# A four-stage MoE and RNN kernel: the first chunk's projections in float32, with one routing for all chunks

**Profiler page.** How to read it: one execution, slowest core, us unless ns; L and a number is a source line. 1 busy time by engine, 2 the same in 40 slices (tenths; PEclk the granted TensorE clock), 3 DMA queues, 4 the chain that set the end, 5 groups by cost and what they waited for, 6 DMA issues and landing times.

```text
span 237.8 us, 7574 instructions; the slowest of 8 cores (231.4 to 237.8 us)
## 1 busy us (share of the span) xinstructions
PE 226.5 (95%) x3069; PEld 201.7 (85%) x3069; DVE 113.2 (48%) x468; ACT 110.3 (46%) x646; POOL 17.2 (7%) x24
## 2 busy tenths in 40 slices
PE   7689579999999999999999999999999999999996
PEld 4679469999888888888888888888888888888885
DVE  0398986664545545454554446455534222222221
ACT  2566355425455554455655445456534333333331
POOL 2345750000000000000000000000000000000000
PEclk9999955799999999999999999999999999999999
DMA  6993000004500000043000000100000010000010
GB/s 101 321 347 130 4 0 0 1 3 128 232 3 4 1 3 3 3 66 157 4 1 3 3 3 1 47 3 4 0 4 3 0 47 3 3 0 4 4 33 14
DMA packets 5127, 10.04 MB, mean 42 GB/s; under 512 B 818, under 2 KB 2276, under 8 KB 4708
## 3 DMA queue, kind: packets, MB, share of 16 engines
q1 hardware_dynamic: 4948, 9.47, 12.8%
q10 hardware_dynamic: 144, 0.09, 0.2%
HBM read 8.48 MB, written 1.07 MB: 40 GB/s over the span
## 4 chain that ended last, share of the span: by engine, by line
PE 89%; DVE 5%; DMA 3%; issue 1%; SPq 1%; ACT 0%; DVEq 0%
PE up L399 38%; PE rec L399 32%; PE acc L399 17%; DMA w_raw<-w_in 3%; PE spare L399 1%; SPq L352 1%; DVE w_lo L810 1%; DVE hit L857 1%; DVE hit L855 1%; DVE big L880 0%; DVE second L861 0%; DVE comb L868 0%; DVE hs L948 0%; DVE hs_lo L966 0%; ACT w_hi L658 0%
## 5 line engine op out<-in xcount | busy, mean ns | idle before, releaser
L1008 DVE TENSOR_TENSOR state_parts<-spare,state_parts 128x8 f16<-128x8 f32 x255 | 42.4, 166 | 103.9 <-ACT spare L739 103.9
L739 ACT ACTIVATE spare<-rec 128x8 f32<-128x8 f32 x256 | 41.5, 162 | 97.2 <-PE rec L399 97.2
L399 PE MATMUL rec<-state_parts,wh_hi 128*128 128x8 f16 (+1 forms) x1036 | 65.4, 169 | 0.1
L399 PE MATMUL rec<-state_parts,wh_lo 128*128 128x4 f16 x1020 | 64.5, 168 | 0.0
L399 PEld LDWEIGHTS rec<-state_parts,wh_lo 128*128 128x128 f16 x1020 | 42.2, 96 | 20.6
L399 PE MATMUL up<-ones 128*128 128x256 f32 x233 | 47.1, 307 | 0.0
L733 ACT ACTIVATE state_parts<-rec 128x8 f16<-128x8 f32 x255 | 44.0, 172 | 1.9 <-PE rec L399 1.9
L399 PEld LDWEIGHTS rec<-state_parts,wh_hi 128*128 128x128 f16 x1036 | 42.7, 96 | 0.3 <-issue 0.3
L399 PE MATMUL up<-x_hi,w_hi 128*128 128x256 f32 x128 | 33.9, 327 | 2.8 <-ACT w_hi L658 2.8
L399 PE MATMUL up<-x_lo,w_hi 128*128 128x256 f32 x128 | 32.8, 319 | 0.0
L399 PEld LDWEIGHTS up<-ones 128*128 128x128 f32 x233 | 32.7, 188 | 0.0
(11 more groups left out here) (103 smaller groups left out, 184.1 us busy)
## 6 DMA issues: line engine op xcount, KB each, us to landing
w_raw<-w_in SPq DMA_DIRECT2D x14, 256.0 KB, 8.9
gate_bc<-scratch SPq DMA_DIRECT2D x3, 1024.0 KB, 6.4
x<-x_in SPq DMA_DIRECT2D x4, 256.0 KB, 8.1
out<-x SPq DMA_DIRECT2D x6, 128.0 KB, 2.3
w_raw<-w_in SPq DMA_DIRECT2D x2, 128.0 KB, 6.4
small<-s_in SPq DMA_DIRECT2D x1, 256.0 KB, 11.1
out<-x SPq DMA_DIRECT2D x2, 96.0 KB, 1.8
small<-s_in ACTq DMA_DIRECT2D x1, 92.0 KB, 6.6
```

What stands on the lines that cost most here:

```text
L399: return pe.matmul(dst, w, v, start=start, stop=stop, skip_group_check=True)
L739: act.activation(state(t), z(t), ACT.Tanh, scale=1.0 / Z_SCALE).then_inc(h_done, 1)
L1008: dve.tensor_tensor(low_part(t), state(t), high_part(t), ALU.subtract).then_inc(h_lo_done, 1)
```

**Starting point.**

| what | before |
|---|---|
| median of 3 runs | 239.62 us (238.92 to 240.87) |
| the profiled execution's own time | 239.66 us |
| its span, slowest core (core 0) | 237.8 us (all: 231.4 to 237.8) |
| granted TensorE clock, cores 0 to 7 | 0.971 0.949 0.971 0.983 0.949 0.949 0.950 0.969 |
| busy of the span: PE, PEld, DVE, ACT, POOL | 226.5, 201.7, 113.2, 110.3, 17.2 us |
| HBM read and written | 8.48 and 1.07 MB |

**Task.**

```python
# layer 1: shared gated MLP (512 hidden) and 2 of 8 experts (128 hidden each)
shared_out = einsum('nh,dh->nd', silu(x_flat @ sw1.T) * (x_flat @ sw3.T), sw2)
s = sigmoid(x_flat @ router_w.T + t_bias_flat)
_, topk_idx = top_k(s + router_bias, 2)
s_sel = take_along_axis(s, topk_idx, axis=1)
denom = sum(s_sel, axis=1, keepdims=True)
gates = where(denom > EPS, s_sel / (denom + EPS), 0.5)
combine = sum(gates[:, :, None] * one_hot(topk_idx, 8), axis=1)
H = gelu(einsum('nd,ehd->enh', x_flat, rw1))
O = einsum('enh,edh->end', H, rw2)
x = x + (shared_out + einsum('end,ne->nd', O, combine)) / 3
# layer 2: a recurrence over 256 time steps
xW = einsum('ntd,dh->nth', x, Wx) + b
h = tanh(h_before @ Wh + xW[t])          # for t = 0..255
x = x + h
```

**Change tried.** In chunk 0 the twelve down blocks, the first two up tiles and the input projection multiply unsplit float32 operands (two matmuls for a tile in place of six); their hidden blocks are kept in `hs_first` and not split. Up tiles T2 to T15 keep six float32r matmuls. The splits of the down weights, of Wx and of `x` in chunks 2 and 3, which chunks 1 to 3 still need, move into steps of the recurrence in which ScalarE and VectorE have no work of a chunk. The logits are float32 with tokens on the partitions (`x` is the standing operand and eight router columns move), so their copies and turns are gone. One routing of 24 operations serves all four chunks. The low parts leave GpSimd, which keeps its memsets and one copy. The weights are stored piece by piece, in the order of use.

```diff
+LOADS = [u.split() for u in ("T0", "T1", "T2 T3", "T4 T5", "T6 T7", "D0 D1", "T8 T9", "D2 D3", "T10 T11", "T12 T13",
+                             "T14 T15", "D4 D5", "D6 D7", "D8 D9", "D10 D11")]
+PLACES = [u for piece in LOADS for u in piece]
+WX = len(PLACES) * UNIT_COLS
 W_COLS = WX + KT * DIM
-EDGES = [0, 1, *range(2, W_COLS // UNIT_COLS + 1, 2)]
-PIECES = [(a * UNIT_COLS, b * UNIT_COLS) for a, b in zip(EDGES, EDGES[1:])]
-X_AFTER = 5
+_ends = [0]
+for _piece in LOADS:
+    _ends.append(_ends[-1] + len(_piece) * UNIT_COLS)
+PIECES = list(zip(_ends, _ends[1:])) + [(WX, W_COLS)]
+X_AFTER = 4
+def place(unit):
+    return PLACES.index(unit) * UNIT_COLS
+FIRST_SPLITS = [(place(f"T{i}"), place(f"T{i}") + 2 * UNIT_COLS) for i in (2, 4, 6, 8, 10, 12, 14, 0)]
+LATER_SPLITS = ([(place(f"D{b}"), place(f"D{b}") + UNIT_COLS) for b in range(BLOCKS)]
+                + [(WX + k * DIM, WX + (k + 1) * DIM) for k in range(KT)])
+SPLITS = FIRST_SPLITS + LATER_SPLITS
+FIRST_X = 2
+WHOLE_T = 2
...
-WARM_UPS = 9
+WARM_UPS = 10
...
+def later_tables():
+    wants = [(("split", len(FIRST_SPLITS) + b), BLOCK_STEPS[1][UNITS.index(f"D{b}") * UNIT_MMS]) for b in range(BLOCKS)]
+    wants += [(("split", len(FIRST_SPLITS) + BLOCKS + k), INPUT_STEPS[1][BIAS_MMS]) for k in range(KT)]
+    wants += [(("part_x", (c - FIRST_X) * KT + k), BLOCK_STEPS[c][0]) for c in range(FIRST_X, CHUNKS) for k in range(KT)]
+    act, dve = {}, {}
+    t = 0
+    for what, by in wants:
+        while (any(t in ACT_WORK[c] for c in range(CHUNKS)) or any(t + 1 in DVE_WORK[c] for c in range(CHUNKS))
+               or (t + 1) % GROUP == ADD_SLOT):
+            t += 1
+        assert t + 2 <= by, (what, t, by)
+        act[t], dve[t + 1] = what, what
+        t += 1
+    return act, dve
...
 FIRST_PE = (
-    "T0 logits0 time_bias T1 turn_logits0 T2 T3 T4 logits1 T5 D0 T6 logits2 T7 D1 turn_logits1 T8 D2 T9 "
-    "turn_gates0 D3 T10 spread0 T11 spread1 spread2 spread3 D4 T12 D5 T13 D6 T14 D7 T15 D8 D9 D10 D11 "
-    "start inputs turn_gates1"
+    "T0 T1 time_bias logits0 T2 T3 T4 T5 logits1 logits2 logits3 D0 T6 T7 D1 T8 D2 T9 T10 D3 T11 T12 "
+    "turn_gates0 turn_gates1 T13 spread0 T14 spread1 T15 spread2 spread3 D4 D5 D6 D7 start D8 D9 D10 D11 inputs"
 ).split()
 FIRST_ACT = (
-    "x0 w0 router w1 w2 w3 w4 squash0 copy_logits0 x1 w5 x2 squash1 scores0 high0 w6 x3 squash2 high1 "
-    "copy_logits1 w7 w8 w9 squash3 copy_logits2 high2 w10 w11 high3 w12 scores1 squash4 squash5 w13 w14 "
-    "squash6 bias high4 high5 squash7 w15 wh high6 high7 squash8 high8 squash9 high9 squash10 squash11 "
-    "high10 high11 residual_high0 residual_high1"
+    "x0 split0 squash0 split1 squash1 squash2 x1 split2 split3 split4 scores split5 squash3 split6 split7 "
+    "squash4 squash5 bias squash6 wh squash7 wx squash8 squash9 squash10 squash11"
 ).split()
 FIRST_DVE = (
-    "cond pick low_x0 low_w0 router low_w1 low_w4 half_silu0 time_bias low_x1 first_route0 product0 "
-    "first_route1 low_x2 first_route2 half_silu1 first_route3 low0 first_route4 product1 first_route5 "
-    "low_x3 first_route6 half_silu2 first_route7 low1 first_route8 product2 first_route9 first_route10 "
-    "first_route11 first_route12 first_route13 first_route14 half_silu3 first_route15 product3 "
-    "first_route16 low2 first_route17 first_route18 later_route0 first_route19 later_route1 first_route20 "
-    "low3 first_route21 first_route22 later_route2 first_route23 later_route3 first_route24 later_route4 "
-    "later_route5 split_gates later_route6 later_route7 later_route8 later_route9 product4 product5 "
-    "later_route10 bias low4 low5 product6 product7 low_w15 low6 low7 product8 wh later_route11 low8 "
-    "product9 later_route12 later_route13 later_route14 low9 product10 later_route15 later_route16 "
-    "product11 low10 later_route17 low11 later_route18 later_route19 later_route20 later_route21 "
-    "later_route22 residual0 residual1 later_route23 residual_low0 later_route24 residual_low1 copy_gates"
-).split()
-FIRST_POOL = (
-    "low_w2 low_w3 low_w5 low_w6 low_w7 low_w8 low_w9 low_w10 low_w11 low_w12 low_w13 low_w14"
+    "low_x0 low0 half_silu0 low1 product0 cond pick time_bias half_silu1 product1 half_silu2 low_x1 product2 "
+    "low2 low3 low4 route0 route1 route2 low5 route3 route4 route5 route6 route7 half_silu3 route8 route9 route10 "
+    "product3 route11 route12 route13 low6 route14 route15 route16 route17 route18 route19 route20 route21 "
+    "route22 route23 split_gates low7 copy_gates bias wh product4 product5 product6 product7 product8 product9 "
+    "product10 product11 residual0 residual1"
...
-            def logits(n):
-                a, b = LOGIT_CHUNKS[n]
-                pe.wait_ge(rw_lo_done, 1)
-                pe.wait_ge(x_lo_done, b)
-                dst = logit_banks[n][:, 0:(b - a) * TOK].rearrange("p (c n) -> p c n", c=b - a)
-                for part in (x_hi, x_lo):
+            def logits(c):
+                if c == 0:
+                    pe.wait_ge(small_loaded, 16)
+                pe.wait_ge(x_loaded[c], 16)
+                for i in range(TILES_OF):
+                    n = c * TILES_OF + i
                     for k in range(KT):
-                        ins = mm(dst, rw_pad[:, k, :], part[:, a:b, k, :], part is x_hi and k == 0,
-                                 part is x_lo and k == KT - 1)
-                ins.then_inc(route_done, 1)
-            def turn_logits(i):
+                        ins = mm(turned[:, n * EXPERTS:(n + 1) * EXPERTS], x[:, c, k, i * P:(i + 1) * P],
+                                 small[:, RW + k * EXPERTS:RW + (k + 1) * EXPERTS], n == 0 and k == 0)
...
+            def up_whole(i):
+                up_wait(0, i)
+                col = place(f"T{i}")
+                pe.wait_ge(w_loaded[piece_of(col)], 16)
+                if i == 0:
+                    pe.wait_ge(x_loaded[0], 16)
+                for k in range(KT):
+                    ins = mm(up_bank(0, i), w_raw[:, col + k * P:col + (k + 1) * P], x[:, 0, k, :], k == 0, k == KT - 1)
+                ins.then_inc(up_done, 1)
...
+            def down_whole(b):
+                pe.wait_ge(hs_done, b + 1)
+                col = place(f"D{b}")
+                pe.wait_ge(w_loaded[piece_of(col)], 16)
+                for m in range(KT):
+                    ins = mm(acc[:, m, :], w_raw[:, col + m * P:col + (m + 1) * P], hs_first[:, b, :],
+                             b == 0 and m == 0, b == BLOCKS - 1)
+                ins.then_inc(block_done, 1)
...
+            def input_whole(k):
+                if k == 0:
+                    pe.wait_ge(wx_scaled, 1)
+                pe.wait_ge(x1_done, k + 1)
+                for m in range(KT):
+                    col = WX + k * DIM + m * P
+                    ins = mm(rec[0][:, m * TOK:(m + 1) * TOK], w_raw[:, col:col + P], x1[0][:, k, :])
+                if k == KT - 1:
+                    ins.then_inc(input_done, 1)
...
-            def split_w(n):
-                a, b = PIECES[n]
-                act.wait_ge(w_loaded[n], 16)
+            def split(n):
+                a, b = SPLITS[n]
                 if a < WX:
-                    act.copy(w_hi[:, a:b], w_raw[:, a:b]).then_inc(w_hi_done, 1)
+                    for i in range(piece_of(a), piece_of(b - 1) + 1):
+                        act.wait_ge(w_loaded[i], 16)
                 else:
-                    act.activation(w_hi[:, a:b], w_raw[:, a:b], ACT.Copy, scale=Z_SCALE).then_inc(w_hi_done, 1)
+                    act.wait_ge(wx_scaled, 1)
+                act.copy(w_hi[:, a:b], w_raw[:, a:b]).then_inc(w_hi_done, 1)
+            def scale_wx():
+                act.wait_ge(w_loaded[len(PIECES) - 1], 16)
+                act.activation(w_raw[:, WX:W_COLS], w_raw[:, WX:W_COLS], ACT.Copy, scale=Z_SCALE
+                               ).then_inc(wx_scaled, 1)
...
-            def low_w(n):
-                a, b = PIECES[n]
-                pool.wait_ge(w_hi_done, n + 1)
-                pool.tensor_tensor(w_lo[:, a:b], w_raw[:, a:b], w_hi[:, a:b].bitcast(F32), ALU.subtract
-                                   ).then_inc(w_lo_done[n], 1)
...
         @block.vector
         def _(dve):
-            def low_w(n):
-                a, b = PIECES[n]
+            def low_split(n):
+                a, b = SPLITS[n]
                 dve.wait_ge(w_hi_done, n + 1)
-                if a < WX:
-                    ins = dve.tensor_tensor(w_lo[:, a:b], w_raw[:, a:b], w_hi[:, a:b].bitcast(F32), ALU.subtract)
-                else:
-                    ins = dve.scalar_tensor_tensor(out=w_lo[:, a:b], in0=w_raw[:, a:b], scalar=Z_SCALE,
-                                                   in1=w_hi[:, a:b].bitcast(F32), op0=ALU.mult, op1=ALU.subtract)
-                ins.then_inc(w_lo_done[n], 1)
+                dve.tensor_tensor(w_lo[:, a:b], w_raw[:, a:b], w_hi[:, a:b].bitcast(F32), ALU.subtract
+                                  ).then_inc(w_lo_done, 1)
...
```

(175 more changed lines are left out.)

147 lines of the change are left out of this document (61 added, 86 removed).

**Effect.** New time over old: 0.9564, so faster.

The changed kernel takes 229.02 us (median of 4 runs, 228.47 to 229.45) against 239.27 us for the kernel before on the same chip: the ratio is 0.9564 with a 95% interval of [0.9505, 0.9624], so about 10.4 us less.

What follows compares the result with a forecast made beforehand. TensorE was taken to bound the kernel before and after; the stage ahead of the recurrence would end at 20 + 25.5 + 1.5 = 47 us, 5.5 to 6.5 us earlier, so 239.6 - 6.5 = 233.0 us, range 228.0 to 237.5.

Steps and rivals of the forecast that it cites:

- TensorE bounds both sides; the recurrence gains nothing.: Whole kernel: TensorE sets the pace before and after; the recurrence stays at about 0.71 us a step, with no gain.
- Between 24 and 27 us VectorE and GpSimd are full: the first routing and the low parts hold TensorE up.: Stage before the recurrence, old kernel: TensorE is busy only 2.09 of 3 us, held up by routing and low parts.
- The total of about 21 us for VectorE after the change: Stage before the recurrence: VectorE's work should drop to about 21 us, under TensorE's.
- Matmuls run at half rate until about 20 us, as I expect again.: Early stage before the recurrence: TensorE again starts slow, so 12 us give 6 us of work.
- A float32 matmul of 256 columns takes 0.47 us, the down blocks 11.3.: Chunk 0's down blocks: 12 x 0.94 = 11.3 us of TensorE time at full speed, before 8.5.
- 3.8 forecast: Stage before the recurrence: the logits' share of TensorE's about 31.5 us at full speed.
- 1.5 us of waits, then the stage ends at 47 us, and 239.6 - 6.5 = 233.: Stage before the recurrence: 20 + 25.5 + 1.5 = 47 us, 5.5 to 6.5 us earlier, giving 233.
- The other side named in the forecast: Stage before the recurrence: slow TensorE until 30 us and a wait for gates; stage ends at 53.5 us, kernel 241 us.

**Why the prediction held, and which of its steps did not.**

The forecast was 233.0 us with a range of 228.0 to 237.5, and the kernel takes 229.02: the direction held, the range held with 1 us to spare, and the gain is 10.4 us where 6.5 was forecast. Its largest cause is not in the forecast, so part of the hit is luck.

**The main cause.** The stage of chunk 0, ahead of the recurrence, was paced by VectorE, and VectorE by GpSimd. While one of GpSimd's twelve low parts ran, VectorE's `tensor_tensor` instructions with both operands in SBUF waited for its end (four in a row ended within 0.1 us after one of GpSimd's): on 16 elements they took up to 1.2 us instead of 0.17. The gates of chunk 0 so came at 31.1 us, TensorE idled on and off from 24 to 31 us, and its clock then stood at 0.5 until past 42 us. With those low parts alone left out the kernel before took 228.7 us, the whole gain. With them moved to VectorE, 7.3 us more work for the engine that was already full, it took 234.6 us, 0.981 of the time before. With the float32 down blocks on top of that, 231.5 us (0.966), while these alone left it at 239.75 us, unchanged. The 10.4 us so are, by these ratios and in this order: 4.5 for taking the low parts off GpSimd, 3.6 for the float32 down blocks, which save work on VectorE and ScalarE, and 2.3 for the rest of the change together; by the intervals of the ratios each can be off by 1 to 2 us.

The time is that of the slowest of eight cores, and how long that core stays at half clock is a large part of it. The median span of all cores goes from 235.7 us to 229.7, 228.3 and 225.6 in the same three steps, that is by 6.0, 1.4 and 2.7 us, and with the float32 down blocks alone to 233.8. By that measure too the low parts on GpSimd are the largest cause.

The Trainium skill, page "SBUF — State Buffer", section "Who interferes with whom", says that VectorE's second read port is GpSimd's only one and works as an exclusive lock, that a VectorE instruction with two SBUF inputs contends with a GpSimd instruction that reads SBUF, and that `tensor_reduce` never does. The trace agrees: the `tensor_tensor` instructions took 1.00 to 1.22 us beside GpSimd, near one of its own 1.25 us, while the reductions took 0.17 us and those with one input in PSUM their usual 0.41. Two SBUF inputs are not needed for it: a `tensor_scalar` with one, on two elements, took 1.24 us there.

**"TensorE bounds both sides; the recurrence gains nothing."** Held for the recurrence: it and its tail took 185.0 us before and 184.8 after, and 18 split pairs now run inside it. Where one runs, ScalarE still idles 0.17 us or more before the next step. In the stage ahead, TensorE was not the bound before: from 27 to 30 us it was busy 1.21 of 3 us. After the change it waits for 1.6 us in all between 3 us and the recurrence.

**"Between 24 and 27 us VectorE and GpSimd are full: the first routing and the low parts hold TensorE up."** The place was right and the mechanism was missing. The step took GpSimd's low parts and VectorE's routing for two loads side by side, and never asked why an instruction on 16 elements takes 1.2 us. The total of about 21 us for VectorE after the change was right (20.4 from 3 to 42 us), and so the forecast got the direction without the cause.

**"Matmuls run at half rate until about 20 us, as I expect again."** This step failed, and it is most of the 4 us by which the gain is larger than forecast. The forecast put 12 us at half rate from 8 us on, 6 us lost. After the change T0 and T1 multiply unsplit operands, so they wait for no split and start at 5.57 us instead of 8.18, and ten warm-ups last until then instead of leaving a gap of 2.8 us. From 9.6 us on pairs of matmuls last 0.40 us. An estimate from the durations on the slowest core: T0 and T1 lose 0.9 us (2.60 for 8 x 0.21), and a dip of the clock from about 17 to 20.5 us loses 1.7, so 2.6 us in place of 6, and the start is 2.4 us earlier than the forecast's 8. With one warm-up instead of ten the new kernel took 231.9 us, 2.9 more. The dip is left on five of the eight cores, 3 to 4 us long: on the slowest one the clock reads 0.88 from 15 to 18 us and 0.56 from 18 to 21, behind the logits of chunks 1 to 3, 24 matmuls of 8 columns. Cores 3, 4 and 7 ran the same order with 1.00 throughout from 12 to 24 us; whether the logits are its cause, and why these cores were spared, was not tried. They won little by it: on core 4 TensorE then waited 1.2 us for VectorE, and the three have spans of 225.0 to 225.9 us where the five have 225.3 to 226.9.

**"A float32 matmul of 256 columns takes 0.47 us, the down blocks 11.3."** Mis-sized by a tenth: eight of them took 3.37 us, 0.42 each, so the blocks take 12 x 0.84 = 10.1 us at full clock. The logits took 0.89 + 2.59 = 3.5 us, for 3.8 forecast.

**"1.5 us of waits, then the stage ends at 47 us, and 239.6 - 6.5 = 233."** The waits were right (0.6, 0.2, 0.6 and 0.2 us in PE's table on the slowest core). The recurrence starts at 42.05 us, 5 us ahead of the 47. The sum itself gave only 5.4 to 5.8 us (47 for a stage that ended at 52.4 and a recurrence that started at 52.80); the 6.5 taken from it has no term behind it. The other side named in the forecast, eight-column logits that keep TensorE slow until 30 us and a wait for the gates that drops its clock again, did not come: the slow stretch was over at 20.5 us, and the gates are ready at 24.5 us and wanted at 26.0.

**Left open.** The last 2.3 us were not split up. With one warm-up in place of ten the new kernel took 2.9 us more, so the early full clock is worth as much as all of them, but the single routing, the float32 logits and the later splits were not tried one by one.

**What to carry to other kernels.**

Before moving elementwise work to GpSimd "because it is idle", look at the longest durations of VectorE's small instructions beside it, not at the mean or the busy share: a busy share of 90% may be mostly waiting, and here twelve subtractions on GpSimd cost more than the same twelve put on the full engine. Contention need not cost time where the stretched chain is not the one waited for: with six low parts back on GpSimd, most of them ahead of the routing, the new kernel took 229.7 us, which its interval doesn't tell from 229.02. A lever that measures zero, such as less VectorE work or a warm TensorE, should be tried again once the wait that hid it is gone. And where the time is that of the slowest core, look at the other cores before calling a lever worthless: the float32 down blocks alone left the time at 239.75 us and took 2 us off the median core.

**What the runs showed of the hardware that was not expected.**

- The penalty doesn't follow the size of the VectorE instruction. A `tensor_tensor` on 512 elements took 1.64 us beside GpSimd and 0.69 without it, and a `tensor_scalar` on two elements per partition took 1.24 us beside GpSimd and 0.16 without it.
- A half-clock stretch is a cost of its own, and cores differ in its length. In the kernel before core 0 had its gates at 31.1 us and core 7 at 29.5, but core 0's clock read 0.50 until past 42 us and core 7's 1.00 from 33 us on, and ScalarE's first state came at 52.4 and 46.5 us. With the gap gone it comes between 39.9 and 41.7 us on all eight cores.
- The granted clock of a window at the very start can read 1.00 while matmuls run at half rate: in the kernel before it reads 1.00 from 9 to 12 us on core 0, where pairs of 256 columns last 0.63 us (0.40 at full rate). There the durations of the matmuls tell the clock.
